# Key preparation moved between slots: context and token transposes earlier in their heads, another order in the run-in

### Which function is being tuned?

```python
x = x + tanh(g_xattn) * xattn(layernorm(x), ctx)
x = x + tanh(g_ffn) * ffn(layernorm(x))
# xattn:
q = (hidden_states @ Wq).reshape(B, Sq, H, D)
k = (encoder_hidden_states @ Wk).reshape(B, Skv, H, D)
v = (encoder_hidden_states @ Wv).reshape(B, Skv, H, D)
q = rmsnorm(q, gq)
k = rmsnorm(k, gk)
attn = softmax(einsum("bqhd,bkhd->bhqk", q, k) * scale)
out = einsum("bhqk,bkhd->bqhd", attn, v).reshape(B, Sq, H * D) @ Wo
```

### Which lines change?

C1 in head 4 and C3 in head 11 move from slot 2 to slot 0. X0 in head 12 moves from slot 4 to the end of slot 3. In the lead X0 comes behind K11 and K12. Three of the first batch's key steps move from period 0 (the first with scores; 3, 2, 3, 2 steps in its slots, then 2, 2, 2, 1) to slot 3 of period -3. GpSimd makes the first quarter of `wk_lo` where it did, and the other three behind `token_roots(0)`.

```diff
-    for c, h, slot in ((1, 4, 2), (2, 8, 1), (3, 11, 2)):
+    for c, h, slot in ((1, 4, 0), (2, 8, 1), (3, 11, 0)):
         RING[h][slot] = f"C{c} " + RING[h][slot]
-    RING[12] = ["K0 K1", "K2 K3", "J0 J1", "J2 J3", "X0"]
+    RING[12] = ["K0 K1", "K2 K3", "J0 J1", "J2 J3 X0", ""]
...
-    EARLY_KEYS = [(-3, 0, 2), (-3, 1, 4), (-3, 2, 3), (-2, 1, 4), (-2, 2, 3), (-2, 3, 3), (-1, 1, 4), (-1, 2, 3), (-1, 3, 3),
-                  (0, 0, 3), (0, 1, 2), (0, 2, 3), (0, 3, 2)]
+    EARLY_KEYS = [(-3, 0, 2), (-3, 1, 4), (-3, 2, 3), (-3, 3, 3), (-2, 1, 4), (-2, 2, 3), (-2, 3, 3), (-1, 1, 4), (-1, 2, 3), (-1, 3, 3),
+                  (0, 0, 2), (0, 1, 2), (0, 2, 2), (0, 3, 1)]
...
-    LEAD_STEPS = "C0 C1 K0 K1 K2 K3 C2 K4 K5 K6 K7 C3 K8 K9 K10 X0 K11 K12"
+    LEAD_STEPS = "C0 C1 K0 K1 K2 K3 C2 K4 K5 K6 K7 C3 K8 K9 K10 K11 K12 X0"
...
-            for i in range(4):
+            def key_weights_lo(i):
...
+            key_weights_lo(0)
...
             token_roots(0)
+            for i in range(1, 4):
+                key_weights_lo(i)
             split_wq(0)
```

### What does the profiler show before the change?

The page is one execution under the profiler, slowest core; times in us unless marked ns, Lnnn a source line. Parts: engine busy times, 40 slices in busy tenths (PEclk is TensorE's granted clock), DMA queues, the critical chain, the costliest instruction groups (busy, mean ns, idle before and its releaser), DMA issues.

```text
span 1955.0 us, 41324 instructions
## 1 busy us (share of the span) xinstructions
PE 1853.3 (95%) x13346; PEld 1294.0 (66%) x13346; DVE 1472.9 (75%) x3264; ACT 1355.7 (69%) x1970; POOL 1016.2 (52%) x1555
## 2 busy tenths in 40 slices
PE   6799999999999999999999999999999999978998
PEld 3467677666766676766766676667666777655665
DVE  5778878887888877887888778887888778855334
ACT  5777777777777777777777777777777777743332
POOL 3356754666466744675466545664566455413003
PEclk9999999999999999999999999999999999999999
DMA  5499999999999999999999999999999999977113
GB/s 189 139 200 229 217 209 219 223 228 202 227 209 234 201 230 204 232 222 198 219 228 211 216 211 223 223 209 227 199 230 204 196 236 239 230 161 295 47 57 97
DMA packets 929519, 399.29 MB, mean 204 GB/s; under 512 B 874768, under 2 KB 902560, under 8 KB 928160
## 3 DMA queue, kind: packets, MB, share of 16 engines
q1 hardware_dynamic: 919136, 364.18, 89.2%
q0 software_dynamic: 10176, 32.51, 5.4%
HBM read 153.30 MB, written 25.20 MB: 91 GB/s over the span
## 4 chain that ended last, share of the span: by engine, by line
PE 79%; DVE 6%; issue 4%; POOL 4%; ACT 2%; SPq 2%; DMA 1%; DVEq 0%; POOLq 0%; ACTq 0%
PE bank L352 17%; PE bank L353 16%; PE bank L354 16%; PE score_banks L352 9%; PE score_banks L354 9%; PE score_banks L353 8%; POOL pq_lo L680 3%; DVE sp L1480 3%; PE bank L915 2%; SPq L511 1%; ACT pq_hi L1221 1%; DMA rk_bcast<-keys_inverse_norms 1%; DVE ht_lo L1672 1%; SPq L505 1%; PE bank L856 1%
## 5 line engine op out<-in xcount | busy, mean ns | idle before, releaser
L1480 DVE CUSTOM_DVE_ANT_0 sp<-score_banks,rk_bcast 128x802 f32<-128x802 f32 (+1 forms) x512 | 507.1, 990 | 244.4 <-PE score_banks L354 229.7
L680 POOL TENSOR_TENSOR pq_lo<-sp,pq_hi 128x1601 f16<-128x1601 f32 x128 | 415.1, 3243 | 513.7 <-ACT pq_hi L1221 513.7
L352 PE MATMUL bank<-pt_hi,ctx_hi 128*128 128x256 f16 (+1 forms) x1664 | 453.5, 273 | 11.1 <-issue 10.6
L354 PE MATMUL bank<-pt_hi,ctx_lo 128*128 128x256 f16 (+1 forms) x1664 | 453.3, 272 | 0.0
L353 PE MATMUL bank<-pt_lo,ctx_hi 128*128 128x256 f16 (+1 forms) x1664 | 453.1, 272 | 0.0
L1214 ACT ACTIVATE sp<-sp,nbias,rq 128x1601 f32<-128x1601 f32 x256 | 439.5, 1717 | 9.4 <-DVE nbias L1490 8.5
L1163 ACT ACTIVATE k_sq<-bank 128x512 f32<-128x512 f32 (+1 forms) x416 | 247.8, 597 | 268.1 <-PE bank L354 241.1
L1221 ACT ACTIVATE pq_hi<-sp 128x1601 f16<-128x1601 f32 x256 | 393.4, 1537 | 51.8 <-DMA pt_lo<-pq_lo 49.3
L352 PE MATMUL score_banks<-ctxt_hi,qp_hi 128*128 128x401 f16 (+1 forms) x1024 | 342.5, 334 | 21.5 <-DVE mx L1480 21.5
L353 PE MATMUL score_banks<-ctxt_lo,qp_hi 128*128 128x401 f16 (+1 forms) x1024 | 341.1, 333 | 0.0
L354 PE MATMUL score_banks<-ctxt_hi,qp_lo 128*128 128x401 f16 (+1 forms) x1024 | 340.9, 333 | 0.0
(11 more groups left out here) (286 smaller groups left out, 3151.3 us busy)
## 6 DMA issues: line engine op xcount, KB each, us to landing
rk_bcast<-keys_inverse_norms SPq DMA_DIRECT2D x128, 800.5 KB, 5.7
split_weights<-w POOLq DMA_DIRECT2D x54, 256.0 KB, 5.6
w<-split_weights SPq DMA_DIRECT2D x8, 1536.0 KB, 17.6
w_f<-_L_ffn_gate_up_proj_dram POOLq DMA_DIRECT2D x32, 256.0 KB, 6.2
ctx_f<-in_ctx_dram SPq DMA_DIRECT2D x8, 768.0 KB
pt_hi<-pq_hi SPq DMA_TRANSPOSE x256, 5.7
pt_lo<-pq_lo SPq DMA_TRANSPOSE x256, 5.2
w_f<-in_L_ffn_down_proj_dram POOLq DMA_DIRECT2D x16, 256.0 KB, 5.9
```

What stands on the lines that cost most here:

```text
L352: pe.matmul(ps, lhs[0], rhs[0], start=start, stop=False)
L354: return pe.matmul(ps, lhs[1], rhs[0], start=False, stop=stop)
L680: pool.tensor_tensor(pq_lo[0][:, 0:KV], SP[u][0][:, :], pq_hi[0][:, 0:KV], ALU.subtract).then_inc(s_lo0, 1)
L1480: dve.tensor_tensor_reduce(two(SP[u][q]), ps, two(RK[u]), 1.0, NEG, ALU.mult, ALU.max, mx2[:, q, j % 2:j % 2 + 1]).then_inc(s_scd, 1)
```

### How fast was the old version?

| what | us |
|---|---|
| median of 3 runs (1957.65 to 1959.73) | 1959.16 |
| profiled execution | 1956.73 |
| its span | 1955.0 |
| TensorE busy | 1853.3 (95%) |
| VectorE busy | 1472.9 (75%) |
| ScalarE busy | 1355.7 (69%) |
| GpSimd busy | 1016.2 (52%) |

### What did the forecast say?

TensorE, busy 95% of the span, was taken as the bound, gains lying only in its waits. 8.0 + 6.3 + 2.2 + 5.9 = 22.4 us less gave 1936.7 us (1.1% less), 8-in-10 range 1930.5 to 1945.5.

### Faster or slower?

The kernel now needs 0.79% less time.

The changed kernel takes 1945.9 us (median of 7 runs, 1941.9 to 1954.17), the kernel before 1959.99 (7 runs, 1957.65 to 1964.23): ratio 0.9921, interval 0.9901 to 0.9940. It is 0.79% faster, about 15 us, where I forecast 1.1% and 22.4 us; 1945.9 lies 0.4 above the upper end of my range; counted by the ratio from the 1959.2 that the forecast started from, it is 1943.7, inside the range near its upper end. The profiled execution is the slowest of the seven: 1954.17, span 1952.4. Its totals therefore say little about the gain (the span is 2.6 us under that of before), while its periods and waits tell much. In one later kernel, X0 behind D12 alone, one of the twelve executions ran in a slow state (2754 us at a granted clock of 0.654) and is left out of its median and ratio.

A forecast was written before the change was run, and what follows sets the result against it.

The forecast's parts named there:

- C1 of head 4: Head 4, seven batches: K3's wait for VectorE's ctxt_lo goes; 1.15 us net per batch, 8.0 in all, ends 7 to 9.3.
- no better in the first slot: Rival for head 4: VectorE's lag becomes equally long waits at P and S7; head 4 gives 0, 1944.8 us; chance 0.10.
- The small wait at P: Head 4: q_lo ends later behind ctxt_lo, so P, with 0.54 us spare, waits 0.1 to 0.2.
- C3 of head 11: Head 11, seven batches: the wait at K3 goes; 0.9 us per batch, 6.3 in all, ends 5.0 and 6.5.
- X0 of head 12: Head 12: Q's 1.00 us wait goes, X0 waits 0.8 for its bank; gain 0.3 per batch, 2.2 in all, ends 0 to 5.5.
- Run-in: Stretch up to and including the first score period: 3.5 - 2.4 + 4.8 = 5.9 us gained, ends 2.5 and 7.5.
- The lead: Run-in: earlier roots bring xn 1.9 us sooner, K11 and K12 ahead of X0 save 1.6; together 3.5, ends 2 and 4.5.
- more: Rival: xn slips between two GpSimd operations and X0's bank is free when it comes; 5 us more, 1931.5; chance 0.09.
- The key steps ahead: Run-in: three key steps moved to three periods ahead of the scores, hidden by nothing, about 0.8 us each; cost 2.4.
- The first score period: Run-in: without three key steps and the waits for ScalarE's squares, 16.35 us becomes 11.5; gain 4.8, ends 3 and 5.4.
- The clock rival: Rival: run-in key steps behind X0 and a wait run at half clock; 1.9 us more, 1938.6; chance 0.04.
- The DMA rival: Rival: DMA queues are the bound, so the steady gain comes back as waits at D0; 5.9 us remain, 1953.3; chance 0.04.

The follow-up runs named there:

- The last kernel: The changed kernel with X0 behind D12 and ahead of N0 and N1, instead of behind J3: 1945.28 us, ratio 0.9922; executed again 1941.94 us, ratio 0.9901.

### Why was the prediction right and wrong?

**C1 of head 4:** right. 13.49 to 13.50 against a forecast 13.55, the waits gone, ctxt_lo where it was put; 7.1 us [2.9, 11.4] measured against 8.0. The rival (no better in the first slot) is refuted. The small wait at P came too, 0.1 long: q_lo ends at 766.44 and P starts at 766.49, where without it TensorE would have gone on at 766.38.

**C3 of head 11:** right. 14.03 against about 14.1, 8.3 us [4.9, 11.8] against 6.3.

**X0 of head 12: this is the step that failed.** I had it gain 2.2 us, with 0 as the worst; the delay of D12 stood in that sum at nothing, without a reason. Locally all came as worked out: X0 waits at the bank, Q does not, the two periods are 0.2 shorter. But I wrote that behind X0 there stand "D11, D12, N0, N1 and S2", and followed only S2 and Q. Who waits for D12 I did not ask: SyncE, whose row of waits in the kernel before is

```profile
SPq L502 <- PE bank L354: 159.3, 76, 5.4
```

76 of 128 heads have SyncE standing there. The part by itself measures 5.3 us of loss [1.6, 9.0], 7.5 below the forecast, as much as the 7 us by which the whole gain fell short. Delaying D12 alone reproduces a loss of this size, and the periods of head 15 show it where it is paid. How much of it remains when C1 and C3 are in as well is shown by those periods alone (6 to 8 us in heads 12 to 0): X0 put back gave no measurable change of the time.

**Run-in:** 5.9 forecast, 6.7 [2.4, 10.8] measured, by terms that did not hold one by one; that their sum came near is in part luck. The lead was worth more than 3.5: against the key steps alone S2 of head 0 came 4.0 to 6.7 sooner. Where it was most, xn slipped in ahead of GpSimd's `wq_lo` (what I had put under *more*), and no key step behind X0 ran at a low clock. The key steps ahead cost 4.0 instead of 2.4. The first score period gave 5.4 instead of 4.8. The next one lost 1.3 in the changed kernel's first trace and 0.1 in its second, so that loss is no part of the change.

**The clock rival** I gave 0.04 and one place, behind X0. In the changed kernel's trace it did not come there (in one of the seven executions with this run-in it did: 0.78 from 30 to 35 us, X0 behind D12 in the change), but at two others: from 44 to 54 us the granted clock is 0.83 (1.00 before), and in head 1 it is 0.78 (0.88 before). The first fall comes behind transposes of the norms and 1.99 us of idle between them:

```profile
44.03 1.04 PE L864 MATMUL bank<-ident,ssc 128*4 128x128 f32 x8
47.06 0.69 PE L864 MATMUL bank<-ident,ssc 128*4 128x128 f32 x5 [1.99 <-issue]
...
48.92 0.63 PE L352 MATMUL bank<-wk_hi,ctxt_hi 128*65 128x512 f16 x1
```

The next key steps start 1.28 apart instead of 0.64. But the kernel before has the same transposes with the same idle time between them, and no fall; its next key step takes 0.38:

```profile
50.79 0.69 PE L861 MATMUL bank<-ident,ssc 128*4 128x128 f32 x5 [1.99 <-issue]
...
52.15 0.38 PE L352 MATMUL bank<-wk_hi,ctxt_hi 128*128 128x512 f16 x1
```

In the 10 us from this row on the clock is 1.00 in five of the six executions with the old run-in and 0.83 in one, and 0.83 in all eight with the new key table. So neither the transposes nor the idle time nor both together decide it, and what does stays open. The Trainium skill ("TensorE: Matmul & The Clock Gate", Part 4 on the PE-mode transpose) says that such a transpose doesn't count as busy time of TensorE in the way of other matmuls, and that the full clock does not engage for it. The fall behind the transposes is in line with that, but in the kernel before the same transposes stand at a clock of 1.00, so the trace does not bear that rule out as what decides here.

**The DMA rival** I gave 0.04 with the argument that the queues move more in the last batch. Its sign came nevertheless: the waits at D were 11 us in the one trace of the kernel before and 26 and 20.6 in the two of the changed kernel, and the gain of X0 came back as such waits. The experiments show that the time at which each transpose is issued counts. That the rate of the queues has no part in it is not shown: the sixteen engines are busy 1.07 and 1.17 in the two slow periods above and 1.14 in the fast one.

### What carries over to other kernels?

When a step is moved or made to wait, list every engine that waits for anything behind it, the DMA-issuing one first; an issue that goes out late in a queue without slack is paid two or three periods on, where no moved instruction stands. A gain inside a period is kept only as far as the transfers that cross it have slack. And price a long wait of TensorE with the clock that it may cost: here 3.0 us of waiting made a period 6.0 longer where the clock fell; another period, where it stayed at 1.00, grew by its waits of 3.1 alone.

### What did the hardware show that I had not expected?

- Waits of the same length are followed by different clocks: 2.37 us before P of head 1 left the period's clock at 0.88, 0.78 or 1.00 in three kernels, a period of 14.37, 15.67 or 12.89 us. The last kernel, executed again, had 0.78 and 15.66.
- Executions of one kernel scatter, and the clock goes with it in part: with D12 late, one of 1980.7 us had a mean clock of 0.991 and one of 1966.9 had 0.994. A late landing costs its wait and sometimes the clock behind it: of two such periods of X0 alone, one (16.96 us) has 0.80 and one (13.75 us) 1.00.
- The issue of a transpose takes SyncE 1.4 to 4.8 us for the same shape, and from issue to landing 3.8 to 11.1, with a median of 5.7 (`pt_hi`, 256 of them in the kernel before).
- VectorE's two xn operations took 3.18 us before, the second of them 2.28, and 1.69 after. Before, GpSimd's subtraction wq_lo (2.12 us long, from 25.79) ran beside them and the second ended 0.15 behind it; after, they end at 23.63 as wq_lo begins. All fourteen traces agree: in ten of them the second xn starts within 0.02 of `wq_lo` and takes 2.28; in the four where it starts 1.05 or more ahead of it, it takes 1.12. The same kernel (X0 behind D12 in the change) did both, and its S2 of head 0 came at 73.16 and at 71.06. That the one operation holds up the other fits all of this, but neither was moved by itself.
